# A gated cross-attention block on one core: the mean rows of batches 1 to 3 added by GpSimd instead of VectorE

**Profiler page.** One profiled execution on the slowest core, in us unless ns is written; L12 is line 12 of the kernel. 1 busy time (PEld: TensorE's weight loads), 2 busy tenths in 40 slices (PEclk: granted clock), 3 DMA queues, 4 the chain that ended last, 5 costly groups with the idle time before them and its releaser, 6 DMA issues.

```text
span 460.9 us, 6568 instructions
## 1 busy us (share of the span) xinstructions
PE 390.8 (85%) x2030; PEld 224.2 (49%) x2031; DVE 288.1 (63%) x980; ACT 204.9 (44%) x346; POOL 190.2 (41%) x320
## 2 busy tenths in 40 slices
PE   7588898786898797698999798889999779789897
PEld 3363534453354454354467464335675333457456
DVE  5768978779987879765362789653738923015001
ACT  4330415269262643275633453665334466622420
POOL 8789333568975586143121134441212512211100
PEclk9787799797597899899999999999999899899999
DMA  8934695910138209275100076910000000000001
GB/s 269 179 112 133 90 187 119 125 39 1 31 110 113 29 4 133 50 90 58 39 20 18 13 93 93 119 22 0 25 26 2 0 3 1 1 23 8 18 4 41
DMA packets 30431, 28.13 MB, mean 61 GB/s; under 512 B 6706, under 2 KB 29688, under 8 KB 30268
## 3 DMA queue, kind: packets, MB, share of 16 engines
q1 hardware_dynamic: 29084, 26.60, 33.1%
q0 software_dynamic: 768, 0.59, 0.6%
q10 hardware_dynamic: 544, 0.52, 0.4%
HBM read 12.62 MB, written 2.10 MB: 32 GB/s over the span
## 4 chain that ended last, share of the span: by engine, by line
PE 58%; DVE 21%; ACT 8%; issue 4%; DMA 4%; SPq 2%; POOL 2%; ACTq 0%; DVEq 0%; POOLq 0%
PE ps_misc L1296 13%; PE ps_misc L1306 12%; PE ps_oacc L1269 6%; DVE ps_sm L947 5%; PE ps_st L1249 5%; PE ps_misc L1119 5%; PE ps_sm L1225 5%; PE ps_misc L1077 4%; PE ps_misc L1286 3%; PE ps_misc L1182 3%; DMA stack<-qp 2%; ACT probs L791 2%; DVE rest L896 2%; ACT L791 2%; SPq L536 2%
## 5 line engine op out<-in xcount | busy, mean ns | idle before, releaser
L947 DVE CUSTOM_DVE_ANT_0 ps_sm<-ps_sm,tri 128x384 f32<-128x384 f32 (+3 forms) x256 | 120.1, 513 | 48.5 <-PE ps_sm L1225 47.3
L675 POOL TENSOR_SCALAR_AFFINE_SELECT probs<-probs 128x256 f32<-128x256 f32 (+1 forms) x160 | 60.1, 380 | 209.2 <-ACT probs L791 206.0
L791 ACT ACTIVATE probs<-ps_st 128x512 f32<-128x512 f32 x160 | 89.6, 597 | 70.1 <-PE ps_st L1249 69.1
L1225 PE MATMUL ps_sm<-stack 97*128 97x384 bf16 (+3 forms) x256 | 64.8, 319 | 9.9 <-DVE rowmax L947 9.2
L1249 PE MATMUL ps_st<-stack 100*128 100x512 bf16 (+3 forms) x256 | 60.5, 317 | 12.1 <-ACT probs L791 11.2
L1296 PE MATMUL ps_misc<-xnT,Wu 128*128 128x512 f32 x128 | 58.3, 601 | 4.3 <-ACT hT L808 3.4
L1306 PE MATMUL ps_misc<-Wd,hT 128*128 128x256 f32 x256 | 57.9, 382 | 0.8 <-ACT hT L808 0.8
L1306 PEld LDWEIGHTS ps_misc<-Wd,hT 128*128 128x128 f32 x256 | 47.9, 190 | 9.7 <-ACT hT L808 1.7
L1269 PE MATMUL ps_oacc<-probs,Vs 128*32 128x256 f32 (+3 forms) x512 | 47.4, 467 | 1.1 <-POOL probs L675 0.9
L1225 PEld LDWEIGHTS ps_sm<-stack 97*128 97x128 bf16 x256 | 23.9, 102 | 49.3 <-DVE rowmax L947 22.4
L1013 DVE TENSOR_TENSOR ob<-ps_misc,X 128x256 f32<-128x256 f32 x16 | 6.8, 424 | 62.3 <-PE ps_misc L1306 62.3
(11 more groups left out here) (153 smaller groups left out, 586.9 us busy)
## 6 DMA issues: line engine op xcount, KB each, us to landing
stack<-kp SPq DMA_DIRECT2D x42, 128.0 KB
stack<-qp SPq DMA_DIRECT2D x42, 128.0 KB
ctxA<-in_ctx_dram SPq DMA_DIRECT2D x8, 512.0 KB, 5.5
X<-in_x_dram SPq DMA_DIRECT2D x4, 512.0 KB, 4.8
out_dram<-ob SPq DMA_DIRECT2D x16, 128.0 KB, 1.7
Wu<-in_L_ffn_W_exp_dram SPq DMA_DIRECT2D x1, 1024.0 KB, 8.5
Wd<-in_L_ffn_W_con_dram SPq DMA_DIRECT2D x1, 1024.0 KB, 10.3
stack<-kp SPq DMA_DIRECT2D x12, 64.0 KB, 2.9
```

Source lines behind the costliest of these rows:

```text
L675: pool.affine_select(out=v, in_=v, compare_op=ALU.is_ge, fill=0.0, base=0, pattern=[[0, nblk], [1, P]], channel_multiplier=-1).then_inc(ma ...
L791: act.activation(probs[:, T * (n % P_RING):T * (n % P_RING) + T], ST[n % ST_RING][:, :], ACT.Exp, scale=SCALE).then_inc(exp_done, 1)
L947: ins = dve.tensor_tensor_reduce(out=SM[n % SM_RING][:, at:at + w], in0=SM[n % SM_RING][:, at:at + w], in1=tri[:, T - w:T], scale=1.0, sca ...
L1225: ins = pe.matmul(SM[n % SM_RING][:, at:at + w], Qs[b % 2][0:KROWS + 1, hh, P * qt:P * qt + P], Ks[b % 2][0:KROWS + 1, hh, 0:w], start=Tru ...
```

**Old kernel.**

- time, median of 3 runs: 462.79 us (460.08 to 463.52)
- the profiled execution: time, span: 462.64 us, 460.9 us
- TensorE matmul busy: 390.8 us (85%)
- VectorE busy: 288.1 us (63%)
- ScalarE busy: 204.9 us (44%)
- GpSimd busy: 190.2 us (41%)
- chain that ended last: TensorE 58%, VectorE 21%, ScalarE 8%, issue 4%, DMA 4%, GpSimd 2%
- granted TensorE clock, mean: 0.926 of full
- eight transposes of 128x128 at 199.59 us, TensorE busy before: 1.16 us
- eight transposes of 128x128 at 359.21 us, after 2.91 us idle: 1.97 us

**Computes.**

```python
def attention(query, key, value, key_padding_mask):      # 16 heads of 16, query LN(x), keys from ctx
    scores = where(causal | padding, finfo.min, q @ k.T * scale)
    attn = softmax(scores)         # a row whose visible keys are all padded: 1/1024 on every key
    return (attn @ v) @ Wo.T + bo
x = x + tanh(g_xattn) * attention(layernorm(x), ctx, ctx, mask)   # x: 4 x 512 x 256, ctx: 4 x 1024 x 256
h = gelu(butterfly(layernorm(x) @ W_exp + b_exp, up_w) + up_bias)  # 1024 hidden
x = x + tanh(g_ffn) * (butterfly(h, dn_w) @ W_con + b_con + down_bias)
```

**Modification.** BASE of batch 0 stays as it was. For batches 1 to 3 VectorE has no BASE step any more. GpSimd waits at the first of the four for the step that wrote mp, and then does three operations per tile: the product of mp with the column of fcol into a buffer of its own, the sum of x and the bias row as before, and the sum of that and the product. OP on VectorE and the rewrite of mp by ScalarE wait on a new semaphore that GpSimd counts up.

```diff
--- before.py
+++ after.py
@@ -333,7 +333,8 @@
         warm_ready = sem("warm_ready")
         select_cleared = sem("select_cleared")
         xn_ready, var_ready, std_ready = sem("xn_ready"), sem("var_ready"), sem("std_ready")
-        base_ready, y_based, up_staged = sem("base_ready"), sem("y_based"), sem("up_staged")
+        base_ready, later_based = sem("base_ready"), sem("later_based")
+        y_based, up_staged = sem("y_based"), sem("up_staged")
         keys_read, keys_summed = sem("keys_read"), sem("keys_summed")
         pad_ready, const_ready = sem("pad_ready"), sem("const_ready")
         negmax_ready, mparts_ready = sem("negmax_ready"), sem("mparts_ready")
@@ -647,7 +648,17 @@
                     if i == 0:
                         pool.wait_ge(xn_ready, xn_turn[("XT", b)] + 1)
                     xt = X[:, NT * b + i, :]
-                    pool.tensor_tensor(xt, xt, rows[:, 1, :], ALU.add).then_inc(rows_added, 1)
+                    if b == 0:
+                        pool.tensor_tensor(xt, xt, rows[:, 1, :], ALU.add).then_inc(rows_added, 1)
+                        continue
+
+                    if i == 0:
+                        wait_drained(pool, "FT", 0, 0, 0)
+                        wait_drained(pool, "MP", b, 0, 0)
+                    mean = pool_tmp[:, i % 2, :]
+                    pool.tensor_scalar(mean, mp[:, b % 2, :], fcol[:, i, b:b + 1], None, ALU.mult)
+                    link(pool.tensor_tensor(xt, xt, rows[:, 1, :], ALU.add))
+                    pool.tensor_tensor(xt, xt, mean, ALU.add).then_inc(later_based, 1)
                 elif name == "RB":
 
                     pool.wait_ge(loaded["rows"], 48)
@@ -776,8 +787,10 @@
                     act.activation(parts[:, 0, :], bank(name, b, i, 0)[:, :], ACT.Identity,
                                    bias=bias).then_inc(rounded, 1)
                 elif name == "MP":
-                    if b >= 2:
-                        act.wait_ge(base_ready, NT * (b - 1))
+                    if b == 2:
+                        act.wait_ge(base_ready, NT)
+                    elif b > 2:
+                        act.wait_ge(later_based, NT * (b - 2))
                     wait_filled(act, "MP", b, 0, 0)
                     drain(act.copy(mp[:, b % 2, :], bank("MP", b, 0, 0)[:, 0:D]), "MP", b, 0, 0)
                 elif name == "ST":
@@ -990,7 +1003,7 @@
                         po[:, :, :, 0:HD],
                         rden.rearrange("p (t j) -> p t j", j=4).unsqueeze(3).to_broadcast(
                             [P, NT, 4, HD]), ALU.mult), "NM", b, i, 0)
-                elif name == "BASE":
+                elif name == "BASE" and b == 0:
 
                     if i == 0:
                         wait_drained(dve, "MP", b, 0, 0)
@@ -1001,7 +1014,10 @@
                 elif name == "OP":
 
                     wait_filled(dve, "OP", b, i, 0)
-                    dve.wait_ge(base_ready, NT * b + i + 1)
+                    if b == 0:
+                        dve.wait_ge(base_ready, i + 1)
+                    else:
+                        dve.wait_ge(later_based, NT * (b - 1) + i + 1)
                     xt = X[:, NT * b + i, :]
                     drain(dve.tensor_tensor(xt, bank("OP", b, i, 0)[:, 0:D], xt, ALU.add),
                           "OP", b, i, 0)
```

**Predicted.** TensorE was taken to wait for masks queued behind GpSimd's added work, hiding VectorE's gain. 462.8 + 0 (batch 1) + 0.5 (batch 2) + 4.5 (batch 3) + 1.0 (lower clock) = 468.8 us, range 464.5 to 472.5.

**Effect.** The kernel now needs 2.8% more time.

The changed kernel took 475.11 us in the median of its 4 runs (475.05 to 476.44) against 462.3 us for the kernel before (460.08 to 463.52): 1.028 times the time before, 95% interval 1.024 to 1.032, so 12.8 us slower. The profiled execution took 476.44 us, its span is 474.7 us. The median lies outside the predicted range of 464.5 to 472.5 us.

What follows compares the result with a forecast made beforehand.

Steps and rivals of the forecast that it cites:

- The path through the masks: Masks ahead of PV: GpSimd takes steps in order, so work put ahead of a mask delays it and TensorE waits.
- the lower clock behind the waits: Batch 3, TensorE idle over 4 us: 1.0 us added, as eight transposes after 2.9 us idle took 1.97, not 1.16.
- Four tiles on GpSimd take 9.8 us: GpSimd's changed steps: product (0.98 us) and add (0.74) join each tile's add (0.74); four tiles about 9.8 us, before 2.95.
- VectorE's freed time is hidden: Batch 2: VectorE loses 2.6 us on the chain, but masks of blocks 4 to 7 end later, about 291.2, hiding it.
- Batch 3: PV part 0 runs 4.5 us later: Masks of blocks 2 and 3 end at 370.2, not 363.9; PV part 0 waits: +4.9 less overlap, 4.5 us.
- Batch 2: +0.5 us: PV part 1, at 290.36 before, meets masks ending about 291.2; VectorE's gain is hidden, net +0.5 us.
- Batch 1: "the masks come just in time", 0: VectorE's share ends while TensorE and ScalarE wait for a stacks transfer, so no gain; masks just in time: 0 us.
- the sum: Whole kernel: 462.8 + 0.5 (batch 2) + 4.5 (batch 3) + 1.0 (lower clock) = 468.8 us.

**Why the prediction was wrong.**

The change made the kernel 12.8 us slower (462.3 to 475.1 us); measured again it was 9.4 us (463.7 to 473.1 us), and it was traced both times. The prediction was 468.8 us, 6.0 us slower, with a range that ended at 472.5. The path through the masks was right, and two things were wrong: the lower clock behind the waits was put at 1.0 us and took 2.2 us behind the wait of batch 3 by itself, and batches 1 and 2 were put at 0 and 0.5 us and cost 2.0 and 4.0 us when each was changed alone.

**The main cause, and it was forecast:** GpSimd works through its steps in order, and the change put four tiles of three operations each ahead of masks that TensorE needs for PV. In the changed kernel TensorE waits 10.4 us for masks in all, before 0.9. With the same GpSimd operations moved behind masks where GpSimd was idle, the kernel took 460.4 us against 463.6 for the kernel before in the same set of runs, and the waits for masks were back at 0.9 us. The amount of GpSimd work does not make the loss (209.4 us busy there, 209.2 in the slow kernel), and its slowing VectorE can make little of it (VectorE was busy for 281.1 us there and 282.9 in the slow kernel); its place in the queue does.

**Four tiles on GpSimd take 9.8 us, a product and two adds each.** Right: in the changed kernel the operations take 0.92, 0.72 and 0.73 us, and the four tiles 9.7 to 10.1 us in the three batches. A few operations took longer while VectorE copied or added from SBUF: one product 1.35 instead of 0.92 us, one add 1.06 instead of 0.73 us.

**VectorE's freed time is hidden.** Right. With the mean rows left out on both engines, so that VectorE was relieved and GpSimd not loaded, the kernel took 461.3 us against 463.6; with GpSimd's operations out of the way of the masks it took 460.4. By medians 2.3 to 3.2 us is what could be had, and none of it shows where the masks wait.

**Batch 3: PV part 0 runs 4.5 us later.** Right. The copy that makes mp starts 6.26 us later than before for reasons further up; with that, PV part 0 would have started at 371.60 and started at 376.06, which is 4.46 us, and 4.46 us again in a second trace. The wait itself was longer, 6.46 us, because TensorE was ready 2.0 us sooner behind mp than before: VectorE's share was gone, and the eight transposes ahead ran at the full clock (1.09 us instead of 1.97). Changed alone, batch 3 cost 7.5 us (471.1 us, ratio 1.013 to 1.021).

**The lower clock behind the waits: 1.0 us for all.** This term was mis-sized. In batch 3 the eight PV matmuls took 1.94 us instead of 1.06 and the feed-forward's first eight 5.33 instead of 3.67; from the start of PV part 0 to the second set it was 7.67 us instead of 5.46, so 2.2 us; the second trace has 2.1 us up to the first Gelu, and the one with batch 3 alone changed 1.1 us. Batch 2 had another 0.8 us in the first trace (PV part 1 to the feed-forward: 4.39 us instead of 3.61) and in batch 1 the eight PV matmuls behind the wait took 1.43 us instead of 1.07; in the second trace both ran at the full clock. The prediction took its 1.0 us from one burst, eight transposes that took 1.97 instead of 1.16 us in the trace before, and two things speak against that. The lower clock does not end with the burst: in that same trace two score matmuls at 361.40 us, behind the transposes, took 1.06 us where they take 0.60 at the full clock. And the row was not a steady one: behind 2.9 to 3.5 us of idle time the same transposes took 1.97 us in the trace before and with batch 3 alone changed, and 1.09 us in both traces of the changed kernel, with batch 2 alone changed and with the mean rows left out. The Trainium skill, page TensorE: Matmul & The Clock Gate, section What's actually happening, gives 1.2 GHz as the clock of an idle array, to be released to 2.4 GHz by activity. The traces agree for the longest waits (3.65, 5.01 and 6.46 us), behind each of which PV took 1.93 or 1.94 us instead of 1.06; behind waits of 2.0 us it took the full clock in two traces of three.

**Batch 2: +0.5 us.** Near where the clock was full, far off for the time. GpSimd's tiles ended at 293.71, the masks of blocks 4 to 7 at 295.79, and PV part 1 started 1.5 us later than before relative to the masks ahead of the changed steps. Where the clock stayed at its full level, in the second trace and with batch 2 alone changed, 0.8 us of that came back before the feed-forward and 0.7 us were left; with the lower clock of the first trace it was 2.3 us. Yet changed alone, batch 2 cost 4.0 us (467.75 against 463.72). Its trace lost 2.7 us in batch 3, 2.4 of them under a lower clock (0.50 for 6.8 us) that came without a wait for a mask.

**Batch 1: "the masks come just in time", 0.** Wrong by the times: changed alone, batch 1 cost 2.0 us (465.5 against 463.6, ratio 1.001 to 1.008). TensorE was ready 1.08 us before its mask in the first trace and 0.64 us in the second. Counted from the matmuls ahead of the changed steps, PV part 0 began 0.4 us later than before in both. Up to the first Gelu behind it the first trace then lost 1.1 us, with PV at the lower clock, and the second gained 0.5 us, with PV at the full one.

**What was not in the sum at all:** 2.8 us of the trace's 13.8 lie in a stretch ahead of the BASE steps of batch 2, at 265 to 272 us, where the granted clock was 0.72 over 12 us instead of 1.00. In a second trace of the same kernel it was 0.86 there, the stretch lost 1.2 us and the span was 5.7 us shorter. Two kernels that are alike up to this stretch had 1.00 and 0.86, so this part varies between executions. The medians still hold more than the stretches with the waits of batches 2 and 3 do in the second trace, which are 7.3 us (0.7 and 6.6) against 9.4 to 12.8 us; for batch 2 alone it is 0.7 against 4.0 us. So lower clock in other stretches seems to go with the change; why, no run shows.

In the first trace the terms of the sum stand at 1.2 for batch 1, 2.3 for batch 2, 4.5 and 2.2 for batch 3, 2.8 for the stretch between and 0.9 for the rest, 13.8 us by the unrounded numbers. That last 0.9 is no effect of the masks: from the first Gelu of one half of batch 3's feed-forward to that of the next it is 17.95 us before and 19.5 us in the changed kernel, but 19.5 us also where the work was only moved or the mean rows were left out; the 0.7 us that are gained behind it stand in the kernel with the work moved as well (72.3 instead of 73.0 us).

**What to carry to other kernels.**

An engine with a low busy share is not free: before giving it work, look at what stands behind the new work in its own queue and who waits for that, and put the work where the engine is idle and nothing urgent follows. Here the same operations went with a time 12.8 us longer at one place of GpSimd's list and 3.2 us shorter at another, further on. Price a new wait of TensorE together with the slower clock that may follow it: here it added 2.2 and 2.1 us to the delay of 4.5 us in the two traces of the changed kernel, and 0.8 us to that of 1.5 us in one trace of three. And take such a price from several traces, since one burst can be slow in one execution and fast in the next.

**What the runs showed of the hardware.**

After a wait of 6.46 us TensorE ran at half speed for the next 1.94 us of PV and about half of a feed-forward set of eight (5.33 us instead of 3.67), and after waits of 5.01 and 3.65 us PV took 1.93 and 1.94 us and the set 5.26 and 4.25 us. But the same idle gaps do not always lower the clock. After a wait of 2.0 us in the same place 16 PV matmuls took 1.92 us in one trace and 1.07 us, the full clock, in two others. After 3.44 us idle eight transposes ran at the full clock (1.09 us), and after 3.46 us in the same place at half of it (1.97 us). With 1.19 and about 1.1 us idle in one place, the granted clock was 1.00 in some traces, 0.86 in others and 0.72 in one, which moved the same work by up to 2.8 us. A single trace is therefore a poor witness for differences of 2 us or so in a kernel with such gaps.

VectorE and GpSimd slowed each other on operands in SBUF. In the changed kernel, in batch 1, VectorE's cast of 128x512 took 1.00 us instead of 0.43 while GpSimd worked on its tiles, and the subtraction behind it 1.10 instead of 0.77:

```profile
188.13 1.00 DVE L913 CAST kp<-rest 128x512 bf16<-128x512 f32 x1
189.17 1.10 DVE L914 TENSOR_TENSOR kp<-rest,kp 128x512 bf16<-128x512 f32 x1
...
189.70 1.35 POOL L659 TENSOR_SCALAR pool_tmp<-mp,cols 128x256 f32<-128x256 f32 x1
```

The Trainium skill, page SBUF — State Buffer, section Who interferes with whom, says that a cast of VectorE can run in a mode that needs the pair of ports it shares with GpSimd, and that whichever of the two instructions was issued first then holds the pair to its end; the cast's extra 0.57 us fits within the add of 0.72 us that GpSimd began 0.01 us before it. On TensorE this cost was small. Where VectorE was slowed, the wait for a mask came right behind: in batch 3 TensorE was idle for 3.44 us instead of 2.91 ahead of the transposes, and soon after waited 6.46 us for the mask. Where GpSimd was slowed, the masks came later: its four tiles took 10.1 us in batches 1 and 2 and 9.7 us in batch 3, so up to 0.4 us of each of the two shorter waits is this.
